# A decoder kernel with a time-warping alignment: where the warp's choices are made

**Profiler page.** One profiled execution on the slowest core, in us unless ns is written; L12 is line 12 of the kernel. 1 busy time (PEld: TensorE's weight loads), 2 busy tenths in 40 slices (PEclk: granted clock), 3 DMA queues, 4 the chain that ended last, 5 costly groups with the idle time before them and its releaser, 6 DMA issues.

```text
span 750.8 us, 7757 instructions
## 1 busy us (share of the span) xinstructions
PE 563.6 (75%) x2060; PEld 311.3 (41%) x2061; DVE 507.3 (68%) x1671; ACT 222.3 (30%) x562; POOL 75.3 (10%) x126
## 2 busy tenths in 40 slices
PE   7987889799899999996830000037999999999882
PEld 4432668576444444443310000034545445454662
DVE  2986767949537898898229996973714236657766
ACT  1664043431433333233620000011132434331104
POOL 1000111101100000001820000021100100000025
PEclk9998999999999999998975555555999999999896
DMA  9900000000000000000165123700001913600003
GB/s 303 302 1 0 1 1 1 0 1 1 0 1 1 0 1 0 0 1 0 34 100 145 24 38 90 227 1 2 0 1 63 403 38 133 259 0 1 0 1 112
DMA packets 31854, 42.97 MB, mean 57 GB/s; under 512 B 13932, under 2 KB 27552, under 8 KB 29508
## 3 DMA queue, kind: packets, MB, share of 16 engines
q1 hardware_dynamic: 31500, 41.63, 18.1%
q10 hardware_dynamic: 312, 0.85, 0.4%
HBM read 35.58 MB, written 6.90 MB: 57 GB/s over the span
## 4 chain that ended last, share of the span: by engine, by line
PE 50%; DVE 35%; issue 9%; ACT 3%; DMA 2%; POOL 0%; SPq 0%; ACTq 0%; DVEq 0%; POOLq 0%
PE PS L762 18%; PE PS L1150 8%; PE PS L1147 7%; DVE Rw L1508 5%; DVE stat L1244 3%; DVE acc L1481 3%; DVE Rw L1504 2%; PE PS L975 2%; DVE X L1273 2%; PE PS L966 2%; DVE pr L1477 2%; PE PS L1106 1%; PE PS L970 1%; PE PS L791 1%; DVE Sm L1337 1%
## 5 line engine op out<-in xcount | busy, mean ns | idle before, releaser
L762 PE MATMUL PS<-XT,gateT 128*128 128x512 f32 x288 | 124.3, 592 | 0.8 <-ACT Vh L649 0.8
L975 PE MATMUL PS<-iotaf,ones 1*128 x52 | 15.0, 355 | 121.7 <-DVE Zi L1587 112.3
L762 PEld LDWEIGHTS PS<-XT,gateT 128*128 128x128 f32 x288 | 54.4, 190 | 68.5 <-issue 68.5
L654 ACT ACTIVATE gs<-PS 128x512 f32<-128x512 f32 x72 | 43.0, 597 | 88.0 <-PE PS L762 84.6
L503 POOL TENSOR_TENSOR rstd<-ve,nhalf 128x4 f32<-128x4 f32 x24 | 29.0, 1207 | 391.9 <-DVE ve L1249 391.9
L1150 PE MATMUL PS<-XT 128*128 128x512 f32 x128 | 66.7, 603 | 0.0
L1147 PE MATMUL PS<-XT 128*128 128x512 f32 x128 | 65.5, 593 | 0.6 <-ACT XT L576 0.6
L975 PEld LDWEIGHTS PS<-iotaf,ones 1*128 1x128 f32 x52 | 12.9, 306 | 124.5 <-issue 124.5
L721 ACT ACTIVATE PS<-PS 128x512 f32<-128x512 f32 x64 | 37.2, 582 | 75.6 <-PE PS L1150 75.6
L1477 DVE TENSOR_TENSOR pr<-gs,Vh 128x512 f32<-128x512 f32 x64 | 43.6, 686 | 16.9 <-ACT gs L654 16.9
L576 ACT COPY XT<-PS 128x256 f32<-128x256 f32 x80 | 27.0, 371 | 65.7 <-PE PS L755 65.6
(11 more groups left out here) (290 smaller groups left out, 1010.4 us busy)
## 6 DMA issues: line engine op xcount, KB each, us to landing
pwt_sb<-fn_process_input_weights SPq DMA_DIRECT2D x13, 1024.0 KB, 7.7
procT<-_process_input_weights_t SPq DMA_DIRECT2D x1, 3072.0 KB, 23.6
gateT<-in_L_attn_gate_W_t SPq DMA_DIRECT2D x1, 2304.0 KB, 11.1
XT<-in_x_t SPq DMA_DIRECT2D x4, 512.0 KB, 7.5
X<-in_x SPq DMA_DIRECT2D x1, 2048.0 KB, 14.0
XT<-n_L_ffn_input_patterns_t SPq DMA_DIRECT2D x1, 2048.0 KB, 13.7
op<-in_L_ffn_output_patterns SPq DMA_DIRECT2D x1, 2048.0 KB, 15.7
out<-X SPq DMA_DIRECT2D x4, 512.0 KB, 3.0
```

The costliest lines, as they stand in the source:

```text
L654: nc.scalar.activation(gs[:, u % 4, :], M[u % 4], ACT.Sigmoid).then_inc(g_sig, 1)
L762: last = nc.tensor.matmul(dst, a, b_, start=i == 0, stop=i == len(parts) - 1)
L975: last = nc.tensor.matmul(KB[:, r:r + 1], ones[0:1, :], iotaf[:, bass.ds(z, 1)], start=True, stop=True)
```

**Timings so far.**

- Runs: 751.45, 751.51, 752.44 us; median 751.51
- Profiled execution: 752.51 us, its span 750.8
- Mean granted TensorE clock: 0.875 of full
- Busy over the span: PE 563.6 us, DVE 507.3, ACT 222.3, POOL 75.3
- Wave, from first step to the last: 390.1 to 460.3 us of the span
- From there to the start of the walks: 460.3 to 494.5
- Walks back: 494.5 to 519

**Task.**

```python
D = sqrt(maximum(aa + bb - 2*ab, 0))            # 154 x 1024 distances
R[i, j] = D[i, j] + min(R[i-1, j], R[i, j-1], R[i-1, j-1])
# from the last cell back to the first:
choice = argmin(stack([R[i-1, j-1], R[i-1, j], R[i, j-1]]))   # diagonal, up, left
ni = where(choice <= 1, i - 1, i)
nj = where((choice == 0) | (choice == 2), j - 1, j)
# every context row on the path is added to the x rows it meets
expanded = zeros((1024, 256)).at[j_idx].add(small[i_idx])
```

**Modification.** The choices are no longer made by VectorE from the relaid values, but in the layout of the wave while it runs. Values no longer go to HBM; for each cell a word of 4 bytes goes there, with two f16 flags in place of one f32 value.

- The minimum of up and diagonal is written into `Dw[:, t]`, a row whose distances have been used (`Dw` has one row more, its distances are shifted by one). It stays there for TensorE; `Mw` is gone.
- TensorE, for each of 14 groups of rows (`CHUNKS`: twelve of 8 rows, two of 4), multiplies by the identity and by minus the identity and sums in PSUM: `up` = diagonal - up, `left` = left - minimum. Each difference is two f32 matmuls of 512 columns (256 for the groups of 4).
- ScalarE turns each difference into a flag with `Sign` and a tiny bias (`least`), and with `Relu` makes the first one 0 or 1. Flags of rows 0 to 63 lie in `XT[1]`, whose content is no longer needed, those of later rows in `tail`.
- VectorE makes the flags of the last four rows with two comparisons.
- The flush has four groups (`FLUSH` = 0, 32, 64, 96, 108) and waits for the flags (`fl_sb`, `fl_end`). The last group is issued half by SP, half by ScalarE.
- `J` is filled from `Rw` directly by 32 small DMAs of SP, two per lane (`joined`), 24 ahead of the flush of rows 64 to 96 and 8 behind it.
- `RR` has three rows per partition in place of four and is read as pairs: `row_flags(k, e)` is a view of 16 runs of 64 f16 elements. `choices`, `low`, `diagf` and `exitf` are gone. `Zo` has its own memory.
- `mu`, `gamma` and `beta` share the semaphore of the context loads (`ld_ctx`), which TensorE's cross-attention now awaits with them. GpSimd makes three more small constants at the start.

The diff, cut to its core:

```diff
         nhalf = sb(top, "nhalf", [P, 4])
+        nident = sb(top, "nident", [P, P])
+        least = sb(top, "least", [P, 2])
...
-        RR = sb(b_mem, "RR", [P, 4, L + 1])
+        RR = sb(b_mem, "RR", [P, 3, L])
...
-        Dw = sb(w_mem, "Dw", [P, T, W])
+        Dw = sb(w_mem, "Dw", [P, T + 1, W])
...
-        Mw = sb(w_mem, "Mw", [P, 2, W])
+        tail = sb(w_mem, "tail", [P, T - 64, W])
...
-        FLUSH = (0, 32, 64, 88, T - 4, T)
+        CHUNKS = [(t, t + 8) for t in range(0, 96, 8)] + [(96, 100), (100, 104)]
+        SPLIT = 64
+        FLUSH = (0, 32, 64, 96, T)
...
+        def flag_words(t0, t1):
+            if t1 <= SPLIT:
+                return XT[1][:, :, :].rearrange("p k n -> p (k n)").rearrange("p (t w) -> p t w", w=W)[:, t0:t1, :]
+            return tail[:, t0 - SPLIT:t1 - SPLIT, :]
...
+        def row_flags(k, e):
+            return RR[:, k, :].bitcast(CODE).rearrange("p (c e w) -> p c e w", e=2, w=W)[:, :, e, :]
...
@@ SP
-            for n in range(len(FLUSH) - 1):
+            def joined(p):
+                t, c0 = HF - 1 + LEAD - SKEW * p, 1 + W * (C - 1 - p)
+                sp.wait_ge(w_row, t + 1)
+                for r in range(2):
+                    sp.dma_start(J[:, r, c0:c0 + W], Rw[32 * r + p:32 * r + p + 65:64, t + 1, 1:W + 1]).then_inc(jn_ld, 16)
+
+            for n in range(len(FLUSH) - 2):
                 t0, t1 = FLUSH[n], FLUSH[n + 1]
-                sp.wait_ge(w_row, t1)
+                if t1 == 96:
+                    for p in range(C - 1, 3, -1):
+                        joined(p)
+                sp.wait_ge(fl_sb, 3 * sum(c1 <= t1 for _, c1 in CHUNKS))
                 for a in range(ARMS):
-                    sp.dma_start(swept(a, t0, t1), Rw[32 * a:32 * a + C, t0 + 1:t1 + 1, 1:W + 1]).then_inc(rw_st, 16)
+                    sp.dma_start(swept(a, t0, t1), flag_words(t0, t1)[32 * a:32 * a + C]).then_inc(rw_st, 16)
+            for p in range(3, -1, -1):
+                joined(p)
+            sp.wait_ge(fl_sb, 3 * len(CHUNKS))
+            sp.wait_ge(fl_end, 2)
+            for a in range(2):
+                sp.dma_start(swept(a, FLUSH[-2], T), flag_words(FLUSH[-2], T)[32 * a:32 * a + C]).then_inc(rw_st, 16)
...
-            for k in (3, 1):
-                for a in range(ARMS):
-                    p0 = 32 * a + (k == 3)
-                    sp.dma_start(RR[p0:p0 + RC, k, 1:L + 1], every_third(wave_r, a, 2 if k == 3 else k)).then_inc(rr_ld[k], 16)
+            for k in range(3):
+                for a in range(2):
+                    sp.dma_start(RR[32 * a:32 * a + RC, k, :], every_third(wave_r, a, k)).then_inc(rr_ld[k], 16)
+            sp.wait_ge(jn_ld, 32 * C)
@@ ScalarE
+            for c, (t0, t1) in enumerate(CHUNKS):
+                up, left = M[2 * (c % 2)], M[2 * (c % 2) + 1]
+                n = W * (t1 - t0)
+                act.wait_ge(fl_mm, 2 * c + 1)
+                nc.scalar.activation(flags(t0, t1, 0), up[:, 0:n].rearrange("p (t w) -> p t w", w=W), ACT.Sign, bias=least[:, 0:1]).then_inc(fl_sb, 1)
+                act.wait_ge(fl_mm, 2 * c + 2)
+                nc.scalar.activation(flags(t0, t1, 1), left[:, 0:n].rearrange("p (t w) -> p t w", w=W), ACT.Sign, bias=least[:, 1:2]).then_inc(fl_sb, 1)
+                act.wait_ge(fl_sb, 3 * c + 1)
+                nc.scalar.activation(flags(t0, t1, 0), flags(t0, t1, 0), ACT.Relu).then_inc(fl_sb, 1)
+            act.wait_ge(fl_sb, 3 * len(CHUNKS))
+            act.wait_ge(fl_end, 2)
+            for a in range(2, ARMS):
+                act.dma_start(swept(a, FLUSH[-2], T), flag_words(FLUSH[-2], T)[32 * a:32 * a + C]).then_inc(rw_st, 16)
...
@@ TensorE
+            for c, (t0, t1) in enumerate(CHUNKS):
+                up, left = M[2 * (c % 2)], M[2 * (c % 2) + 1]
+                n = W * (t1 - t0)
+                pe.wait_ge(w_row, t1)
+                if c >= 2:
+                    pe.wait_ge(fl_sb, 3 * c - 5)
+                nc.tensor.matmul(up[:, 0:n], ident[:, :], Rw[:, t0:t1, 0:W], start=True, stop=False)
+                nc.tensor.matmul(up[:, 0:n], nident[:, :], Rw[:, t0:t1, 1:W + 1], start=False, stop=True).then_inc(fl_mm, 1)
+                if c >= 2:
+                    pe.wait_ge(fl_sb, 3 * c - 4)
+                nc.tensor.matmul(left[:, 0:n], ident[:, :], Rw[:, t0 + 1:t1 + 1, 0:W], start=True, stop=False)
+                nc.tensor.matmul(left[:, 0:n], nident[:, :], Dw[:, t0:t1, :], start=False, stop=True).then_inc(fl_mm, 1)
@@ VectorE
-                V.tensor_tensor(Mw[:, t % 2, :], Rw[:, t, 0:W], Rw[:, t, 1:W + 1], ALU.min).then_inc(w_min, 1)
+                V.tensor_tensor(Dw[:, t, :], Rw[:, t, 0:W], Rw[:, t, 1:W + 1], ALU.min).then_inc(w_min, 1)
...
-                V.tensor_tensor_scan(Rw[:, t + 1, 1:W + 1], Mw[:, t % 2, :], Dw[:, t, :], Rw[:, t + 1, 0:1] if t else 0.0,
+                V.tensor_tensor_scan(Rw[:, t + 1, 1:W + 1], Dw[:, t, :], Dw[:, t + 1, :], Rw[:, t + 1, 0:1] if t else 0.0,
                                      ALU.min, ALU.add).then_inc(w_row, 1)
...
-            dve.wait_ge(rw_st, ALL_ROWS)
+            t0 = CHUNKS[-1][1]
+            V.tensor_tensor(flags(t0, T, 0), Rw[:, t0:T, 0:W], Rw[:, t0:T, 1:W + 1], ALU.is_gt).then_inc(fl_end, 1)
+            V.tensor_tensor(flags(t0, T, 1), Rw[:, t0 + 1:T + 1, 0:W], Dw[:, t0:T, :], ALU.is_ge).then_inc(fl_end, 1)
...
-            def choices(k):
-
-                last = (k + 2) % 3 if k else 3
-                diag, up, left = RR[:, last, 0:L], RR[:, last, 1:L + 1], RR[:, k, 0:L]
-                dve.wait_ge(rr_ld[last], 16 * ARMS)
-                tick(V.tensor_tensor(low[:, k, :], diag, up, ALU.min))
-                tick(V.tensor_tensor(diagf[:, k, :], diag, up, ALU.is_gt))
-                settle(1)
-                dve.wait_ge(rr_ld[k], 16 * ARMS)
-                tick(V.tensor_tensor(exitf[:, k, :], left, low[:, k, :], ALU.is_ge))
...
             def onward(k):
 
                 z = Zc[:, k - 1, :]
-                tick(V.tensor_tensor(code[:, 0, :], diagf[:, k, :], z[:, 2:L + 2], ALU.mult))
+                dve.wait_ge(rr_ld[k], 16 * ARMS)
+                tick(V.tensor_tensor(chunked(code[:, 0, :]), row_flags(k, 0), chunked(z[:, 2:L + 2]), ALU.mult))
                 settle()
                 tick(V.tensor_tensor(code[:, 1, :], code[:, 0, :], z[:, 1:L + 1], ALU.max))
                 settle()
-                tick(V.tensor_tensor(code[:, 0, :], code[:, 1, :], exitf[:, k, :], ALU.mult))
+                tick(V.tensor_tensor(chunked(code[:, 0, :]), chunked(code[:, 1, :]), row_flags(k, 1), ALU.mult))
```

More of the change, by code:

```diff
@@ L165, in decoder @@
         inside = sb(p_mem, "inside", [P, 2, L], CODE)
-        diagf = sb(p_mem, "diagf", [P, 3, L], CODE)
-        exitf = sb(p_mem, "exitf", [P, 3, L], CODE)
         code = sb(p_mem, "code", [P, 2, L], CODE)
-        low = sb(p_mem, "low", [P, 3, L])
-        Zo = low[:, 0:2, :].bitcast(CODE)
+        Zo = sb(p_mem, "Zo", [P, 2, 2 * L], CODE)
         gain = code
         jsum = sb(p_mem, "jsum", [B, 2, L])
+        beyond_pw = sb(p_mem, "beyond_pw", [P, 4 * L])
         owT = sb(p_mem, "owT", [P, NOUT])
@@ L242, in decoder @@
         ZB, KB = M[5], M[0]
-        ld_wq, ld_ws, ld_ctx, ld_vec, ld_x = (sem(n) for n in ("ld_wq", "ld_ws", "ld_ctx", "ld_vec", "ld_x"))
+        ld_wq, ld_ws, ld_ctx, ld_x = (sem(n) for n in ("ld_wq", "ld_ws", "ld_ctx", "ld_x"))
         ld_xt = [sem(f"ld_xt{g}") for g in range(NG)]
@@ L363, in every_third, with swept @@
             return bass.AP(tensor=dram.tensor, offset=dram.offset + (a * WROWS + LEAD + s0) * L, ap=[[3 * L, RC], [1, L]])
+        def swept(a, t0, t1):
+            return bass.AP(tensor=wave_r.tensor, offset=wave_r.offset + (a * WROWS + t0 + a % 2) * L + (C - 1) * W,
+                           ap=[[SKEW * L - W, C], [L, t1 - t0], [1, W]])
         @block.sync
@@ L674, in _ @@
                                              M[u % 4][0:HF, :].rearrange("p (c w) -> p c w", w=W), ACT.Sqrt, scale=2.0).then_inc(d_rt, 1)
+            act.wait_ge(consts, 10)
+            for c, (t0, t1) in enumerate(CHUNKS):
[11 more added lines that the diff above has]
+                act.dma_start(swept(a, FLUSH[-2], T), flag_words(FLUSH[-2], T)[32 * a:32 * a + C]).then_inc(rw_st, 16)
+            act.wait_ge(wr_pad, 16 * B)
             act.wait_ge(pad_ok, 1)
             act.wait_ge(rw_st, ALL_ROWS)
-            for k in (0, 2):
-                for a in range(ARMS):
-                    act.dma_start(RR[32 * a:32 * a + RC, k, 1:L + 1], every_third(wave_r, a, k)).then_inc(rr_ld[k], 16)
+            for k in range(3):
+                for a in range(2, ARMS):
+                    act.dma_start(RR[32 * a:32 * a + RC, k, :], every_third(wave_r, a, k)).then_inc(rr_ld[k], 16)
             act.wait_ge(io_f, 2)
@@ L1551, in own_exits_beside @@
                 if part == 0:
-                    tick(V.tensor_tensor(code[:, k, :], diagf[:, k + 1, :], iotam[:, :], ALU.add))
```

(5 more changed lines are left out.)

59 lines of the change are left out of this document (35 added, 24 removed).

**After the run.** New time over old: 0.9874, so faster.

The changed kernel took 743.96 us, the median of 4 runs (742.82 to 746.1), beside 751.98 us for the kernel before on the same chip (4 runs, 751.45 to 752.55). The ratio is 0.9874, with a 95% interval of 0.9836 to 0.9911. Its profiled execution took 744.22 us (span 742.5). Against the profiled execution of before, 752.51, that is a gain of 8.3 us where 10.5 were forecast; from median to median it is 8.0. The mean granted clock is 0.921 where it was 0.875, mostly because TensorE now works through the wave: there the clock is 0.94 where it was 0.50.

A forecast was written before the change was run, and what follows sets the result against it. VectorE, working without a pause from the join to the walks, was taken as the bound; removing 10.5 us of choices, other terms 0, took 752.5 to 742.0, or 741.0 for a median, range 738 to 745.5.

The forecast's parts named there:

- rival 1: VectorE's strided f16 flag reads after the join fall to one element a cycle: +3.1 us, 744.1 us; chance 0.10.
- rival 2: After the wave, the 12-row flush lands at 469 or later, RR at 472.5 to 474: 742 to 744; 0.12 with rival 3.
- rival 3: TensorE's clock falls in the wave's last groups: 474.3 in place of 471.4, 743.9 us; chance 0.12 with rival 2.
- What goes: Between join and walks, VectorE's three groups of choices leave the chain: 10.5 of 23.1 us removed, 12.6 left.
- The clock: TensorE beside the wave, pausing 1.75 us between 3.4 us streams, has full clock from about 402 on.
- The wave in company: TensorE and ScalarE working beside the wave slow VectorE by 0 to 0.4 us, taken as 0.
- Flags at the end: At the wave's end, ScalarE's flags finish at 460.2 and VectorE's two compares, 0.8 us, are hidden by busy queues.
- f16 work on flags: Six VectorE operations on relaid flags after the join stay at 0.69 us each: 0 of a possible 3.1 us added.
- The join starts as before: After the wave, J lands and the join starts at 466.4, ending at 471.4: 0 to 0.9 us earlier, taken as 0.
- RR is in time by 1.2 us: After the last flush lands at 467.0, RR of k = 0 is there at 470.2, before the join ends at 471.4.
- The sum: Whole kernel: 10.5 us removed, join, RR, last flush and flags 0: 742.0 us profiled, 741.0 for a median.
- forecast proper: Whole kernel at full clock with nothing behind the wave late: 738.5 to 743 us; chance 0.68.

The follow-up runs named there:

- e7: The changed kernel run a third time with no edit: 747.27 us, ratio 0.9903 to the kernel before.
- e5: The changed kernel with the third flush ending at row 88 and four of J's pieces issued by ScalarE: 739.74 us, ratio 0.9805 to the kernel before.
- e1: The changed kernel run again with more rounds and no edit: 744.05 us, ratio 0.9883 to the kernel before.
- e6: The kernel before with only J's filling changed, from Rw by 32 small DMAs ahead of the flushes: 754.12 us, ratio 1.0004 to the kernel before.
- e3: The changed kernel with the third flush ending at row 88 instead of 96 and J's pieces split to fit: 741.91 us, ratio 0.9844 to the kernel before.
- e2: The changed kernel with all of J's pieces issued ahead of the third flush: 746.27 us, ratio 0.9898 to the kernel before.
- e4: The changed kernel with each of TensorE's differences computed twice, the second over the first: 768.57 us, one run.

**Why the prediction was right, and where a step failed.**

The range of 738 to 745.5 us held the measured 743.96, and the direction is right. The middle, 741.0, was not met: it lies 3.0 us below the median, and the profiled gain was 2.2 us smaller than forecast. The range had been drawn so wide that it also held rival 1 and most of rivals 2 and 3, so that lying inside it says little about the steps; and in the set of e7 the changed kernel's median, 747.27, lies outside it (there the kernel before is 2.3 us slower than in the first set, too). Step by step:

**What goes.** Held. From the first operation on RR to the walks it is 12.83 us where 12.6 were forecast; 0.2 are new gaps between `Zc` and what follows it. 10.3 of 10.5 us came.

**The clock.** Held, and it was the largest risk. TensorE's timeline after (start, us, line, what; in brackets the idle time before):

```profile
406.51 1.12 PE L1067 MATMUL PS<-Rw,identx 128*128 128x512 f32 x2 [1.32 <-DVE Rw L1575]
...
411.75 1.13 PE L1067 MATMUL PS<-Rw,identx 128*128 128x512 f32 x2 [1.54 <-DVE Rw L1575]
...
417.10 1.12 PE L1067 MATMUL PS<-Rw,identx 128*128 128x512 f32 x2 [1.65 <-DVE Rw L1575]
```

It pauses 1.3 to 1.65 us in each 5.2 (1.7 were forecast) and keeps 1.00 from 404 to 458, as the window above shows. The nearest row, a pause of 1.63 us at full clock, turned out the right one to go by, and the slower stretch with its pause of 2.23 us the wrong one. By the rule of the Trainium skill, TensorE: Matmul & The Clock Gate, section "A second HAM failure mode: psum-queue depth-cycling", a stream of this kind could have swung between the levels; this trace doesn't agree, for pauses of this length with four banks.

**The wave in company.** Held. The groups of VectorE's instructions after, columns as in the earlier trace rows:

```profile
L1575 DVE TENSOR_TENSOR_SCAN Rw<-Dw,Rw 128x64 f32<-128x64 f32 x107 | 37.6, 352 | 0.2
L1569 DVE TENSOR_TENSOR Dw<-Rw 128x64 f32<-128x64 f32 x108 | 24.3, 225 | 18.4 <-DMA Dw<-wave_d 14.5
...
L1631 DVE TENSOR_TENSOR code<-code,Zc 128x1024 f16<-128x1024 f16 x2 | 1.4, 693 | 0.1
```

The minimum takes 225 ns as in the earlier trace rows, and 108 rows take 70.1 us as before.

**Flags at the end.** Held. ScalarE's last flag and VectorE's two comparisons, timeline of after:

```profile
461.03 0.41 ACT L722 ACTIVATE tail<-tail 128x256 f16<-128x256 f16 x1
...
461.19 0.43 DVE L1579 TENSOR_TENSOR tail<-Rw 128x256 f16<-128x256 f32 x1
461.54 0.42 DVE L1580 TENSOR_TENSOR tail<-Rw,Dw 128x256 f16<-128x256 f32 x1
```

ScalarE's end at E + 0.3 (E - 0.1 was forecast) and VectorE's at E + 0.8, both hidden behind SP's queue. In e5 that cover is gone, and the 0.8 us stand on its chain, as the prediction priced them; a piece of that chain:

```profile
459.42 0.43 DVE tail L1584
```

**f16 work on flags.** Held. Reading the relaid flags, in runs of 64 elements, takes as long as reading 1024 in a row:

```profile
474.07 0.69 DVE L1600 TENSOR_TENSOR code<-RR,iotam 128x1024 f16<-128x1024 f16 x1 [0.48 <-DMA RR<-wave_r]
...
477.85 0.69 DVE L1629 TENSOR_TENSOR code<-RR,Zc 128x1024 f16<-128x1024 f16 x1
```

That is the 692 ns of the earlier trace rows, and rival 1 is out. By the rule of the Trainium skill, VectorE: DVE Perf Modes, section "What auto-detection actually checks", this was to be expected: here the trace agrees.

**The join starts as before.** Failed by 1.24 us. Two terms of the sum were mis-sized. The late flush of four took 4.13 us to issue where 3.79 were taken from the earlier trace rows. The eight pieces of J took 4.87, at 0.52 from start to start with one stall of 1.24, where 0.41 apiece had been taken from RR's loads, 3.3 together. The last J was issued 2.1 us later than forecast (466.07, with the 0.92 us taken off by which E lies later); it landed in 1.58 where 2.41 were taken, which gave 0.8 back.

**RR is in time by 1.2 us.** Failed. Shifted in the same way, RR is first read at 473.15, and 470.2 was forecast: 2.95 late. Of that 2.16 is the last flush, landed at 469.16 where 467.0 was forecast: 0.2 from the flags of row 96, 0.35 from the flush's issue, 1.6 from J's issue. The other 0.8 is RR itself, 4.0 us from the landing of the flush to the first operation where 3.2 were taken. The join was 1.24 late too, so VectorE waits 0.48.

**The sum.** From E to the walks 8.5 us were gained: 10.5 - 1.24 (join later) - 0.48 (wait for RR) - 0.3 (gaps in and behind the join). Outside this piece the profiled execution lost 0.9 at the start and gained 0.7 at the end: 8.3. At both places TensorE ran at another clock. The wave started at 391.03 instead of 390.12. A row of the chain after, from the distances ahead of the wave, and then the same place before:

```profile
353.42 2.85 PE PS L1019 x4
```

```profile
353.58 1.72 PE PS L966 x4
```

Before, this stretch ran at full clock from its first four matmuls on; after, in that execution, they still took 2.85. That is the execution and not the change: in e1 and e7, the same changed kernel, the four took 1.72, and in e6, which has the TensorE program of before, 2.85. At the end it is the other way round: the first such four after the walks took 3.00 us, 3.71 before; there, too, it varies (3.25 in e1, 3.71 in e5).

So the forecast proper, in which nothing behind the wave is late, is not what happened. What happened is rival 2, a late flush, which had 0.12 together with rival 3: its flush lands at 469 or later (469.16 here), its RR comes at 472.5 to 474 (473.15), its time is 742 to 744, and the median lies there. What makes the flush late is SP's issuing together with the transfer ahead of it. The terms that were mis-sized are J's eight issues (4.87 us for 3.3), the issuing of the flush ahead of them (4.13 for 3.79) and the load of RR (4.0 for 3.2), and with them went the 1.2 us by which RR was to be in time.

**What stays open.** The changed kernel's runs fall at 742 to 743 and at 747 to 749 within one set (e7), those of before lie between 751.1 and 757.5, and e5's six within 2.6 us. Over nine profiles the wave's first step lies between 388.6 and 392.2 with nearly the same program ahead of it. From there to the walks the three profiles of the changed kernel repeat, and over all nine the rest behind the walks takes 255.2 to 257.2. So in the profiles the spread lies ahead of the wave and behind the walks, in stretches that no edit of the experiments touched; none of the executions at 747 to 749 was profiled. The granted clock would be its likeliest source: the longer runs have lower means (0.910 to 0.918 against 0.925 in e7). But cold time ahead of the wave, added up over the profiles, doesn't follow the wave's start cleanly. That wasn't settled, and six runs don't show that e5 is freer of it. For the same reason what e3 gains on the changed kernel is surer in the table above, from E, than in the medians.

**What to carry to other kernels.**

When work leaves the busy engine at a join, list what every DMA queue has to issue from the last producer to the join, piece by piece, with the prices of the shape at hand: here it decided 4.6 us (25.7 against 21.1 from E to the walks). A DMA of two short runs costs its queue as much time as one of 104 KB, so tiny transfers belong on a queue that has time to spare; merely to put them ahead of the last bulk gained nothing (e2), since the bulk then left later. And bulk should leave early: cutting one group sooner (row 88 instead of 96) made the last transfer larger and the stretch from E to the walks 2.5 us shorter.

**What the runs showed of the hardware.**

- Issuing a DMA of two runs of 64 elements costs SP 0.47 us, 0.52 from start to start, and one of the eight behind a flush in flight 1.24; those of RR, 104 KB each, cost 0.41.
- The four DMAs of a 32-row flush cost 0.31, 0.49, 1.31 and 1.89 us to issue in the chain of after: the more is already under way, the longer the issue. ScalarE's two issues of the last flush took 1.87 us with that flush under way and 0.88 without it (e5), though those of e5 carry 20 rows in place of 12.
- A TensorE at full load beside the wave that reads what VectorE has just written (e4), with ScalarE at work too, costs VectorE nothing: 351 ns a scan, 352 before.
- TensorE kept its full clock with pauses of 1.3 to 1.65 us in every 5.2 us for over 50 us.
